# A graph kernel in which GpSimd waits for TensorE's progress at more points

**Trace summary.** The page is one execution under the profiler, slowest core; times in us unless marked ns, Lnnn a source line. Parts: engine busy times, 40 slices in busy tenths (PEclk is TensorE's granted clock), DMA queues, the critical chain, the costliest instruction groups (busy, mean ns, idle before and its releaser), DMA issues.

```text
span 4566.7 us, 59972 instructions
## 1 busy us (share of the span) xinstructions
PE 2798.6 (61%) x15986; PEld 1687.6 (37%) x15986; DVE 3038.2 (67%) x4974; ACT 1460.4 (32%) x4824; POOL 3315.3 (73%) x3420
## 2 busy tenths in 40 slices
PE   0010200002777777776799999999967777777769
PEld 0000200001222222222466666666644455444445
DVE  8973970003555555555588888888867787777762
ACT  2000000001333333333233333333245555555541
POOL 1777777777777777777777777777767777777760
PEclk9999999999999999999799999999989999999987
DMA  6020100002444444445644444444455666565572
GB/s 225 8 48 12 36 7 7 7 7 60 109 108 108 108 108 108 108 108 98 107 130 127 130 131 134 133 125 132 131 137 155 158 156 157 154 158 155 156 124 49
DMA packets 556283, 481.88 MB, mean 106 GB/s; under 512 B 224454, under 2 KB 475592, under 8 KB 555848
## 3 DMA queue, kind: packets, MB, share of 16 engines
q0 software_dynamic: 153760, 303.39, 27.2%
q1 hardware_dynamic: 362664, 142.20, 11.9%
q10 hardware_dynamic: 39808, 35.70, 2.5%
HBM read 425.27 MB, written 55.72 MB: 105 GB/s over the span
## 4 chain that ended last, share of the span: by engine, by line
POOL 38%; PE 26%; issue 20%; DVE 6%; DMA 6%; ACT 2%; ACTq 1%; DVEq 0%; POOLq 0%; SPq 0%
POOL sorted L423 16%; POOL room L444 12%; POOL acc L444 10%; PE ps L1186 4%; PE ps L1252 3%; PE ps L1136 3%; PE ps L1243 2%; DMA acc<-t_rows,acc 2%; PE ps L1281 2%; DVE room L764 2%; PE ps L1293 2%; DMA room<-h_rows,rw 2%; PE ps L1207 1%; PE ps L1327 1%; PE ps L1386 1%
## 5 line engine op out<-in xcount | busy, mean ns | idle before, releaser
L423 POOL DMA_INDIRECT sorted<-srec,spos x1564 | 1590.5, 1017 | 565.7 <-issue 462.2
L1186 PE MATMUL ps<-room 128*128 128x512 f32 x1760 | 833.2, 618 | 886.1 <-DVE room L628 885.9
L444 POOL DMA_INDIRECT acc<-t_rows,acc x880 | 839.7, 954 | 296.6 <-issue 254.7
L444 POOL DMA_INDIRECT room<-h_rows,rw x880 | 832.1, 946 | 277.8 <-issue 261.9
L1186 PEld LDWEIGHTS ps<-room 128*128 128x128 f32 x1760 | 324.8, 194 | 1393.8 <-DVE room L628 1023.7
L946 ACT ACTIVATE room<-room,rw 128x160 f32<-128x160 f32 x880 | 304.7, 416 | 716.6 <-DMA room<-h_rows,rw 716.6
L658 DVE TENSOR_TENSOR room<-room,ps 128x768 f32<-128x768 f32 x220 | 209.9, 954 | 459.3 <-DMA room<-h_rows,rw 457.4
L1386 PE MATMUL ps<-ws,acc 128*128 128x448 f32 x880 | 424.7, 609 | 114.4 <-ACT acc L1102 114.4
L856 DVE TENSOR_TENSOR acc<-acc,ps 128x768 f32<-128x768 f32 x220 | 209.9, 954 | 250.5 <-issue 167.9
L645 DVE TENSOR_TENSOR acc<-acc,ps 128x512 f32 x440 | 300.4, 683 | 48.1 <-PE ps L1186 14.1
L1366 PEld LDWEIGHTS ps<-acc 128*128 128x128 f32 x1760 | 277.9, 199 | 94.0 <-issue 92.8
(11 more groups left out here) (170 smaller groups left out, 4843.5 us busy)
## 6 DMA issues: line engine op xcount, KB each, us to landing
room<-h_columns SPq DMA_DIRECT2D x784, 128.0 KB
sorted<-srec,spos POOLq DMA_INDIRECT x1564
sorted<-acc ACTq DMA_DIRECT2D x1, 14080.0 KB, 53.9
room<-h_rows,rw POOLq DMA_INDIRECT x880, 2.7
acc<-sorted SPq DMA_DIRECT2D x44, 320.0 KB, 3.7
acc<-t_rows,acc POOLq DMA_INDIRECT x880, 3.0
srec<-in_rec POOLq DMA_DIRECT2D x46, 272.0 KB
t_rows<-base ACTq DMA_DIRECT2D x49, 176.0 KB
```

Source lines behind the costliest of these rows:

```text
L423: nc.gpsimd.indirect_dma_start(out=eD[l], out_offset=bass.IndirectOffsetOnAxis(ap=spos[:, h, k:k + 1], axis=0), in_=srec[:, h, k * r:(k + ...
L444: nc.gpsimd.indirect_dma_start(out=dst, out_offset=None, in_=table, in_offset=bass.IndirectOffsetOnAxis(ap=idx, axis=0)).then_inc(done, 16)
L1186: last = t.matmul(ps[:, 2 * (s % 2) + w, :], oh[:, s % 2, 2 * w + cc, :], xu[:, t5, 2 * w + cc, 3 * V:XU], start=(cc == 0), stop=(cc == 1))
```

**Old kernel.**

| what | value |
| --- | --- |
| time, median of 3 (lowest to highest) | 4569.34 us (4545.67 to 4569.79) |
| the profiled execution's own time, its span | 4568.42 us, 4566.7 us |
| busy share of the span: TensorE, VectorE, ScalarE, GpSimd | 61%, 67%, 32%, 73% |
| first and second scatter, L423 | 1564 indirect DMAs, mean 1017 ns |
| gathers, L444 | 880 of 946 ns in layer one, 880 of 954 ns in layer two |
| mean granted TensorE clock | 0.971 of full speed |

**Task.**

```python
edge_index = stack([src, dst])
h = relu(layernorm(x))
# layer 1: rows of h gathered by edge, messages, segment sum, then a node update
xj0, xj1 = split(h[dst])
m0, m1 = tp(xj0, xj1, e0, e1, ...)          # edge attributes e0, e1
agg = segment_sum(merge(m0 + d0, m1 + d1), src, N)
x = x + h + merge(u0 + ud0, u1 + ud1)       # tensor product of h and agg, per node
# layer 2: rows gathered by edge, gated messages, segment sum, linear output
h = relu(layernorm(x))
scale = sigmoid(edge_scalars @ W_rad.T + b_rad)
agg = segment_sum(messages(h[src], edge_feat) * scale, dst, n)
x = x + linear(h + agg)
```

**Patch.** GpSimd gets further waits on semaphores that TensorE raises. No data path, buffer or operation changes. In a piece of the second scatter the waits stand at 8 steps in place of 4, each for one product more. In layer one a pair's first gather waits for the sums of the pair three before it (before: five), and its fourth gather for those of the pair two before it. In layer two the wait for the slot stays; added are waits for the gates of the third pair before it (first gather), for the sums of the fourth (second gather), and for the turned attributes of the second (third gather).

```diff
-STEPS = (0, 4, 9, 13)
+STEPS = (0, 2, 4, 6, 9, 11, 13, 15)
...
                         if behind is not None and k in STEPS:
 
-                            pool.wait_ge(z0_mm, behind * 8 + 2 * STEPS.index(k))
+                            pool.wait_ge(z0_mm, behind * 8 + STEPS.index(k))
                             pool.sem_inc(pool_go, 1)
...
-                at_least(pool, summed[0], q - TSLOTS + 1)
+                at_least(pool, summed[0], q - 2)
                 pool.sem_inc(pool_go, 1)
                 for c in range(4):
+                    if c == 3:
+
+                        at_least(pool, summed[0], q - 1)
+                        pool.sem_inc(pool_go, 1)
                     rows_of(hD, xu[:, s % TSLOTS, c, 0:RH], rw0[:, s, c, 0:1], row_in[0][s % TSLOTS])
...
                 at_least(pool, v_add, q - TSLOTS + 1)
+                at_least(pool, gate_mm, q - 2)
                 pool.sem_inc(pool_go, 1)
                 for c in range(4):
+                    if c == 1:
+
+                        at_least(pool, summed[1], q - 3)
+                        pool.sem_inc(pool_go, 1)
+                    if c == 2:
+
+                        at_least(pool, attr_t, q - 1)
+                        pool.sem_inc(pool_go, 1)
                     rows_of(tD, tb[:, s % TSLOTS, c, :], rw1[:, s, c, 0:1], row_in[1][s % TSLOTS])
```

**Effect.** The edit cost 0.61% of the run time.

The kernel takes 4589.02 us (median, 4566.54 to 4620.55) where the kernel before takes 4562.25 us (4544.03 to 4584.31) in the same session: a ratio of 1.0061, 95% interval 1.0047 to 1.0076, so 28 us slower by the ratio (the two medians are 26.8 us apart). The profiled execution after took 4582.61 us, its span is 4580.9 us.

What follows compares the result with a forecast made beforehand. GpSimd was taken to bound both pair stages at 1.25 us a gather, TensorE and VectorE the nodes. 4569 + 13 (layer two's later gathers) + 3 (steady stretches) - 3 (shorter records' wait) = 4582 us, range 4552 to 4612.

Steps and rivals of the forecast that it cites:

- the steady stretches: Both layers away from layer one's end: new instructions hide like the old ones; 0 to 5 us allowed, loops' ends included.
- Which bound: Both pair stages: GpSimd bounds them, 1.25 us a gather and 5.00 us a pair; in the node stage TensorE and VectorE.
- The instructions hide: Steady stretches: the new instructions on GpSimd should hide like the old ones.
- A landing later by 1 us fits. I allow 0 to 5 us: Layer one's wait before the fourth gather, the tightest: some 1.7 us to spare; 0 to 5 us allowed for the layers.
- The scatter's later start: End of layer one: the last gather waits until about 2213 us, so the second scatter starts some 15 us later.
- That nearly all of it reaches the end: After the second scatter: layer two's gathers move by 10 to 15 us, and nearly all of that reaches the end.
- Layer two and what comes back: Layer two: the 17.48 us wait for records at 4431 may shrink, but last pairs' rows land at 6.7 us; 3 us back.
- the records' wait may vanish without gain: End of layer two: fewer gathers before the records may shrink their 17.48 us wait, but rows land at 6.7 us a pair anyway.
- The scatter's finer steps: Second scatter: the finer steps lie between the old ones; nothing allowed for them.

**Why the prediction was right in its range, and where its steps were not.**

**The main cause.** The kernel became 28 us slower (ratio 1.0061, 1.0047 to 1.0076) because of the tighter waits of layer one. With these alone it was 1.0052 times the time before (1.0023 to 1.0081), and in the traces layer two's first multiplication starts 24.5 us later, with the whole change 21.4 us. GpSimd issues a gather every 1.25 us without pause in that stage, so what it loses in a stall it never gets back. Before, it could be four pairs ahead of the sums, and sums that came late were absorbed. Now it stops when a pair's sums come late, and that happens where rows land over 1 us late and TensorE then runs at its lower clock, and at the end of the layer, where a pair's rows land only every 6.7 us.

**Direction and size.** Forecast were 4582 us and slower by 13 us in the sum, within a range of 4552 to 4612. Measured were 4589.02 us, and 28 us slower than before. The direction holds; the loss was taken at half its size. That the forecast time lies only 7 us off is in part luck: it started from 4569.34 us, the median of three runs, and the kernel before took 4562.25 us beside the result. The largest chance, 0.54, stood on a change within 0.5%; slower by over 0.5% had 0.34, and the ratio lies there, though its interval reaches down to 1.0047. There is luck in the direction too: the steady stretches, taken at next to nothing, lost about as much as the last pairs, which alone left hardly anything at the next stage.

**Which bound.** That GpSimd's stream of 1.25 us gathers bounds layer one holds: between the stalls the spacing after is the same, and twelve gathers fewer by 2100 us reach the end of the layer as a last sum 13.1 us later. For layer two no run tests it apart.

**The instructions hide.** This holds. With the further wait put in but asking for the old value, 807 gathers were issued in the window where 808 were before, and the time ratio was 0.998 (0.9951 to 1.001).

**The step that failed: "A landing later by 1 us fits. I allow 0 to 5 us".** The forecast held the lateness of a landing against the slack before the fourth gather of a pair, 1.7 us, and took the sums at 3.70 us always. The slack was somewhat less: before a release shows in a gather's start some 0.7 us pass (sums done by 1169.00 us, gather at 1169.64), which leaves 1 us. That alone costs little: with TensorE's granted clock at 1.00 over the sums, landings 1.06 to 1.37 us late cost GpSimd 0.02 to 0.26 us. What was left out is the clock. In the kernel after, one landing was 1.1 us late, TensorE had been idle for 2.44 us in place of 1.24, and its granted clock was 0.58 between 1163.4 and 1167.5 us, which is mostly at the 1.2 GHz level. The sums of that pair, 3.70 us at full clock, took over 5 us, so they ended about 2.9 us late and stopped GpSimd for 1.78 us beyond its usual gap. Of nine late landings up to 2100 us five were followed by such a clock (0.57 to 0.69), and these cost 1.60 to 3.04 us each. With the layer's first sums, which took 6.2 us and cost 1.2, that is 11.2 us where 0 to 5 were allowed, and the gathers are 12 behind by then. The same landing near 1570 us shows both: after the whole change its sums ran at 1.00 and the gather stood 0.50 us; with layer one's waits alone they ran at 0.57 and it stood 2.08 us. With the new waits in the first 210 pairs only the gathers were 17 behind, and layer two's first multiplication came 19.5 us later.

The Trainium skill ("Perfetto Trace Analysis", DMA Instruction — SWDGE (GPSIMD)) says that such a DMA's profiled end is the end of writing its descriptors and not of moving the data. The trace agrees: a gather is busy for 0.95 us, and in a steady stretch of the kernel before, the rows of a pair are used 2.7 us after its fourth gather starts (1507.67 and 1504.93 us). That gap is why a steady 1.25 us rhythm on GpSimd says nothing of how regularly the rows arrive.

**The scatter's later start.** Forecast were 15 us, all made in the last pairs. It was 26.7 us. From 2100 us on GpSimd waits for the sums 19.9 us in five places, where before it waited 5.8 us in two: 13 us more beyond the usual gaps, near the 15 forecast. The rest are the stalls of the stage, 11.2 us, and the 1.7 us of a later first gather. Where the last ten pairs alone had the new waits, the scatter started 10.9 us later. The forecast also set the scatter's DMAs 1.26 us apart. Most are, but some take longer and loads stand between them, so all 782 take 1.43 us each on the average; nothing in the sum hung on it.

**That nearly all of it reaches the end.** This failed for the part made in the last pairs: the forecast saw the 11.65 us that the gathers waited behind the scatter and took nothing off for it. With the new waits there alone, 10.9 us at the scatter's start became 1.9 us at layer two's first multiplication, and the time ratio was 1.0008 (0.9982 to 1.0034). What absorbed it was on the way: the gathers' wait after the scatter was 11.65 us before and 5.15 us in that run, and before, the first rows were in use at 3338.19 us while the first multiplication came at 3339.96, behind the clearing of the accumulator. A delay of the scatter counts only beyond the nodes' own end. In the kernel after, the nodes' side (last sum, then the clearing) is 12.5 us late by itself, and the scatter's side adds 8.9 us more, together the 21.4 us.

**Layer two and what comes back.** Forecast were next to nothing lost and 3 us back. Its three waits stopped GpSimd 16.4 us in all beyond the usual gaps, and the wait of 17.48 us for the last records is gone. From the first to the last multiplication the stage takes 1133.1 us for 1128.5, so the exchange cost 4.6 us in these two traces. With these waits alone the whole time was 1.0001 (0.9972 to 1.0029). That the records' wait may vanish without gain holds: the last pairs are multiplied at the same pace with it and without it (6.80 and 6.91 us apart before, 6.76 and 6.64 us after).

**The scatter's finer steps.** Nothing was forecast, and with them alone the ratio was 0.9982 (0.9958 to 1.0006).

**What stays open.** How layer one's loss divides into stalls and last pairs is shown by the marks in the traces, not by the times: the two halves alone gave 1.0013 and 1.0008, both with intervals that hold zero change, and together they make less than the 1.0052 of both at once, though not beyond the intervals. A part of that is expected, as each half alone meets slack that the other has used up when both are there. Why some rows land 1 us late was not tried; the nine places are the same before and after (1158.84 and 1243.83 us, for instance, and 1161.76 and 1248.78). Nor is it shown why TensorE's clock falls behind some of them and not behind others: the idle time did not decide it, since after 2.44 us the clock fell and after 2.67 us it stayed at 1.00. Why the last pairs' rows land at 6.7 us a pair was not tried either.

**What to carry to other kernels.**

Count the slack of a new wait from the moment when its release can still start the next instruction in time, and hold it against the latest end of the work that it waits for, not against the mean and not against the lateness of the input alone (here rows 1.1 us late became sums 2.9 us late through TensorE's clock). On the engine that bounds a stage each stall is kept in full; run-ahead that is never waited for is what absorbs them. A delay of work beside the critical path is to be held against its own slack first: 10.9 us at the scatter's start were 1.9 us at the next stage.

**What the runs showed of the hardware.**

The output stage behind the last multiplication takes anything from 74 to 114 us with the same instructions (to the end of the span: 98.2 us before, 86.4 after, 74.9 with the eight steps alone, 114.1 with the further wait at the old value). It goes with the granted clock: over these stretches it was 0.71, 0.82, 0.96 and 0.58 in the mean. TensorE is busy almost throughout, and the clock falls to 0.50 at some moment, early, late or, with the new waits in the last ten pairs only, not at all. Windows of before, of the eight steps alone, and of the old value (busy times, then granted clock, DMA share, GB/s):

```profile
4500.00:4520.00 20.00, 20.00 (x86) 13.22 (x85) 2.67 (x6) 4.26 (x8) 0.00 (x0) 0.81 0.21 66
4520.00:4540.00 20.00, 20.00 (x57) 12.70 (x57) 2.54 (x6) 2.13 (x4) 0.00 (x0) 0.50 0.10 33
```

```profile
4500.00:4520.00 20.00, 20.00 (x101) 13.37 (x101) 4.27 (x10) 4.26 (x8) 0.00 (x0) 1.00 0.21 66
4520.00:4540.00 20.00, 20.00 (x106) 13.64 (x104) 3.73 (x9) 4.68 (x10) 0.00 (x0) 1.00 0.21 66
```

```profile
4500.00:4520.00 20.00, 20.00 (x57) 12.65 (x58) 2.66 (x6) 2.13 (x4) 0.00 (x0) 0.50 0.11 34
4520.00:4540.00 20.00, 20.00 (x58) 12.58 (x56) 1.78 (x4) 2.92 (x6) 0.00 (x0) 0.50 0.15 49
```

In equal windows 86 and 57 matmuls stand against 101 and 106. The moment differs between executions whatever was changed: this difference of up to 40 us is of the size of the spread of one kernel's times (4544.03 to 4584.31 us before). So the profiled spans of two kernels say little here, and the marks ahead of this stage say more. Why the clock falls there is not shown.
